# Dealing the tokens of a mixture of experts per sequence, and adding the experts' rows into the shared rows in DRAM

## The diff under test

1. Every expert gets a region of rows in a table `meta_d` in DRAM, prefilled with entries for padding. At each sequence's end VectorE picks out its experts (`choose`), TensorE ranks the tokens by 8 matmuls (`rank`) and VectorE makes positions and softmax weights (`allot`), in the slot after the one that has the logits of the sequence's last chunk. GpSimd writes the entries (token, token, weight) with 8 indirect DMAs a sequence, 4 behind the last step of each of two slots (`store_meta`). The one-hot matmuls and the dealing for all chunks go.
2. After phase 1 only the last sequence's entries and small tables (first row and expert of each tile) remain to be made.
3. SyncE loads each tile's gather indices and its scatter indices with weights from `meta_d`, a small DMA each, at an address it reads from SBUF.
4. VectorE multiplies each tile's weights by the expert's scale; the results are scattered with an adding DMA (`compute_op=ALU.add`) into `shared_d`. Each adding scatter waits for the one before to land. `picked_d` goes.
5. At the end `shared_d` is read, 0.5 MB a sequence, and normalised; the weighting on VectorE goes, and it takes half of the residual additions from GpSimd. The residual is loaded during the first 8 tiles; before, residual and shared rows were loaded ahead of the first tile.

```diff
+            sp.dma_start(meta_d, empty).then_inc(meta_empty, 16)
+            sp.dma_start(shared_d[TOKENS:, :], xf[0:P, :]).then_inc(meta_empty, 16)
...
+            sp.wait_ge(tables_ready, 2)
+            sp.wait_ge(meta_out, 128 * SEQS + 16)
...
+            def first_row(j):
+                return sp.value_load(start[0:1, bass.ds(j, 1)], min_val=0, max_val=META - P)
+
+            def gather_index(j, i):
+                at_j = bass.ds(first_row(j), C)
+                with nc.allow_non_contiguous_dma(reason="one index a row"):
+                    sp.dma_start(gidx[i % 4][:, :], meta_d[at_j, 0:1]).then_inc(gidx_in[i % 4], 16)
+
+            for j in range(4):
+                gather_index(j, j)
+
+            def tile_slot(j, i, m):
+                if has(j, 0):
+                    at_j = bass.ds(first_row(j), C)
+                    if not isinstance(j, int) or j >= 4:
+                        sp.wait_ge(added, 16 * (j - 3))
+                    with nc.allow_non_contiguous_dma(reason="an index and a weight a row"):
+                        sp.dma_start(sidx[i % 4][:, :], meta_d[at_j, 1:3]).then_inc(sidx_in[i % 4], 16)
+                if has(j, 4):
+                    sp.wait_ge(gathered[i % 4], 16 * (m + 1))
+                    gather_index(j + 4, i)
+                if isinstance(j, int) and j < SEQS:
+                    at_g = slice(j * 4 * C, (j + 1) * 4 * C)
+                    sp.dma_start(cx[:, j * 4:j * 4 + 4, :], res_d[at_g, :].rearrange(four, p=P)).then_inc(known_in, 16)
+
+            run_tiles(sp, tile_slot)
+            sp.wait_ge(added, 16 * TILES)
...
+            def rank(rb):
+
+                n, before, ones = CPS * EXPERTS, k16("before"), k16("ones")
+                pe.wait_ge(both_ready, rb + 1)
+                nc.tensor.matmul(A4[:, P:P + n], before, both[:, :], start=True, stop=False)
+                for i in range(1, CPS):
+                    nc.tensor.matmul(A4[:, P + i * EXPERTS:P + n], ones, both[:, 0:n - i * EXPERTS], start=False, stop=i == CPS - 1)
+                for i in range(CPS):
+                    last = nc.tensor.matmul(A4[:, P + n:P + n + EXPERTS], ones, both[:, i * EXPERTS:(i + 1) * EXPERTS],
+                                            start=i == 0, stop=i == CPS - 1)
+                last.then_inc(rank_ready, 1)
...
                             if c == 2:
                                 pe.wait_ge(exp_step, 6 * b + 1)
+                                if later(b):
+                                    pe.wait_ge(ranked, 2 * b + 1)
                             if isinstance(t, int) and t == 1:
...
+                        if later(b):
+                            rank(b - 1)
                     scores(0)
                     scores(1)
...
+            pe.wait_ge(decayed, 4 * CHUNKS)
+            rank(SEQS - 1)
             slot(SEQS, 2, {"ffn"})
 
-            for i in range(TOPK * CHUNKS):
-                pe.wait_ge(hot_ready, 2 * i + 2)
-                nc.tensor.matmul(A2[:, 0:2 * (TILES + 1)], hot_r[:, i % 4, :], hot_t[:, i % 4, :, :].rearrange("p a t -> p (a t)"),
-                                 start=i == 0, stop=i == TOPK * CHUNKS - 1).then_inc(hot_used, 1)
...
+            def choose(rb, last_chunk):
+
+                dve.wait_ge(top_step, 3 * last_chunk + 3)
+                nc.vector.tensor_tensor(pick[:, :, :, :].rearrange("p c k e -> p (c k) e"), k32("iota8").unsqueeze(1).broadcast_to(rows8),
+                                        top_i[:, :, :].rearrange("p c k -> p (c k)").unsqueeze(2).broadcast_to(rows8), ALU.is_equal)\
+                    .then_inc(picked, 1)
+                nc.vector.tensor_tensor(diff[:, :], top_v[:, :, 0], top_v[:, :, 1], ALU.subtract).then_inc(diff_ready, 1)
+                dve.wait_ge(picked, rb + 1)
+                nc.vector.tensor_tensor(both[:, :].rearrange("p (c e) -> p c e", e=EXPERTS), pick[:, :, 0, :], pick[:, :, 1, :],
...
+                                        ALU.add).then_inc(both_ready, 1)
+
+            def allot(rb):
+
+                n = CPS * EXPERTS
+                dve.wait_ge(rank_ready, rb + 1)
+                dve.wait_ge(ranked, 2 * rb + 1)
+                nc.vector.tensor_tensor(place_of[:, :, :], A4[:, P:P + n].rearrange("p (c e) -> p c e", e=EXPERTS),
+                                        base[:, :].unsqueeze(1).broadcast_to((P, CPS, EXPERTS)), ALU.add).then_inc(ranked, 1)
+                dve.wait_ge(ranked, 2 * rb + 2)
+                nc.vector.tensor_tensor(base[:, :], base[:, :], A4[:, P + n:P + n + EXPERTS], ALU.add).then_inc(ranked, 1)
+                nc.vector.tensor_tensor(prod[:, :, :, :], pick[:, :, :, :],
+                                        place_of[:, :, :].unsqueeze(2).broadcast_to((P, CPS, TOPK, EXPERTS)), ALU.mult).then_inc(spot_step, 1)
+                dve.wait_ge(meta_out, 128 * rb + 16)
+                dve.wait_ge(meta_step, 2 * rb + 1)
+                nc.vector.tensor_copy(meta[:, :, 0:2], token[:, :].unsqueeze(2).broadcast_to((P, CPS * TOPK, 2))).then_inc(meta_step, 1)
+                dve.wait_ge(spot_step, 2 * rb + 1)
+                nc.vector.tensor_reduce(spot[:, :], prod[:, :, :, :].rearrange("p c k e -> p (c k) e"), axis=X, op=ALU.add).then_inc(spot_step, 1)
+                dve.wait_ge(meta_step, 2 * rb + 2)
+                nc.vector.tensor_scalar(token[:, :], token[:, :], float(SEQ), None, ALU.add).then_inc(meta_step, 1)
+                dve.wait_ge(tanh_ready, rb + 1)
+                weights = meta[:, :, 2:3].bitcast(F32).rearrange("p (c k) o -> p c k o", k=TOPK)
+                for k, sign in ((0, 0.5), (1, -0.5)):
+                    nc.vector.tensor_scalar(weights[:, :, k, :], diff[:, :].unsqueeze(2), sign, 0.5, ALU.mult, ALU.add)
+                dve.wait_ge(spot_step, 2 * rb + 2)
+                nc.vector.tensor_copy(spot_i[:, :], spot[:, :]).then_inc(spots_ready, 1)
...
                     dve.wait_ge(top_step, 3 * uu + 2)
-                    nc.vector.tensor_copy(top_i[:, bass.ds(uu, 1), :], i8[:, 0:TOPK].unsqueeze(1)).then_inc(top_step, 1)
+                    nc.vector.tensor_copy(top_i[:, uc, :], i8[:, 0:TOPK]).then_inc(top_step, 1)
+                    if uc == CPS - 1:
+                        choose(ub, uu)
...
+                if "attend" in on and c == 2 and later(b):
+                    allot(b - 1)
...
+            allot(SEQS - 1)
+            piece_left()
...
+
+            def then(ins):
+
+                done[0] += 1
+                ins.then_inc(table_step, 1)
+                dve.wait_ge(table_step, done[0])
+
+            wide, eights = (P, TILES + 1, EXPERTS), (P, EXPERTS, EXPERTS)
+            tiles_f, until, gap, room = filled
+            dve.wait_ge(ranked, 2 * SEQS + 1)
+            then(nc.vector.scalar_tensor_tensor(filled_i[:, :], base[:, :], float(P - 1), k32("region"), ALU.add, ALU.subtract))
+            then(nc.vector.tensor_scalar(filled_i[:, :], filled_i[:, :], 7, None, ALU.logical_shift_right))
+            then(nc.vector.tensor_copy(tiles_f[:, :], filled_i[:, :]))
+            then(nc.vector.tensor_tensor(tri[:, :, :], k32("upto").rearrange("p (a b) -> p a b", b=EXPERTS),
+                                         tiles_f[:, :].unsqueeze(1).broadcast_to(eights), ALU.mult))
+            nc.vector.tensor_scalar(gap[:, :], tiles_f[:, :], -float(P), float(REGION), ALU.mult, ALU.add)
+            then(nc.vector.tensor_reduce(until[:, :], tri[:, :, :], axis=X, op=ALU.add))
+            then(nc.vector.tensor_tensor(passed_by[:, :, :], k32("iotat").unsqueeze(2).broadcast_to(wide),
+                                         until[:, :].unsqueeze(1).broadcast_to(wide), ALU.is_ge))
+            nc.vector.tensor_reduce(owner_f[:, :], passed_by[:, :, 0:EXPERTS - 1], axis=X, op=ALU.add)
+            then(nc.vector.tensor_tensor(gaps[:, :, :], passed_by[:, :, :], gap[:, :].unsqueeze(1).broadcast_to(wide), ALU.mult))
+            nc.vector.tensor_copy(owner[:, :], owner_f[:, :]).then_inc(tables_ready, 1)
+            then(nc.vector.tensor_reduce(start_f[:, :], gaps[:, :, :], axis=X, op=ALU.add))
+            nc.vector.scalar_tensor_tensor(start[:, :], k32("iotat"), float(P), start_f[:, :], ALU.mult, ALU.add).then_inc(tables_ready, 1)
             while left:
                 piece_left()
...
-            for i in range(TOPK * CHUNKS):
-                k, c = i % TOPK, i // TOPK
-                if i >= 4:
-                    dve.wait_ge(hot_used, i - 3)
-                nc.vector.tensor_scalar(hot_r[:, i % 4, :], k16("iota"), row_f[:, k, c:c + 1], None, ALU.is_equal).then_inc(hot_ready, 1)
-                nc.vector.scalar_tensor_tensor(hot_t[:, i % 4, :, :], k32("iotat").unsqueeze(1).broadcast_to((P, 2, TILES + 1)),
-                                               tile_f[:, k, c:c + 1], vals[:, c, k, :].unsqueeze(2).broadcast_to((P, 2, TILES + 1)),
-                                               ALU.is_equal, ALU.mult).then_inc(hot_ready, 1)
...
                     dve.wait_ge(ea_hi, j)
```

(137 more changed lines are left out.)

213 lines of the change are left out of this document (66 added, 147 removed).

## The program it belongs to

```python
x = x + layernorm(attention(layernorm(x)))       # linear attention, 16 heads, chunks of 128 tokens
x = x + layernorm(moe(layernorm(x)))

logits = h @ router_w                            # 8 experts
top_logits, top_indices = top_k(logits, 2)
scores = softmax(top_logits)
# each token goes to its two experts: f = h @ w1[e]; g, u = split(f); out = (silu(g) * u) @ w2[e]
combined = sum over the two of scores * out
shared = silu(h @ w_gate) * (h @ w_up) @ w_down
moe = combined + shared
```

## Baseline

| | |
|---|---|
| median of 3 runs | 1191.89 us (1191.23 to 1193.88) |
| profiled execution | 1193.81 us, its span 1192.0 us |
| busy PE / DVE / ACT / POOL | 79% / 64% / 47% / 50% of the span |
| PE busy in 300 to 600 us (phase 1) | 256.45 of 300 us; DVE 238.91, POOL 174.90 |
| PE busy in 740 to 780 us (dealing) | 25.63 of 40 us; DVE 38.22, POOL 0 |
| PE busy in 820 to 1000 us (tiles) | 180.00 of 180 us; DVE 70.77, POOL 94.57 |
| PE busy in 1150 to 1192 us (combining) | 0 of 42 us; DVE 29.66, POOL 30.91 |
| chain that ended last | PE 50%, DVE 21%, POOL 9%, issue 9%, ACT 6%, DMA 3% |

### One profiled run, no edit

The page is one execution under the profiler, slowest core; times in us unless marked ns, Lnnn a source line. Parts: engine busy times, 40 slices in busy tenths (PEclk is TensorE's granted clock), DMA queues, the critical chain, the costliest instruction groups (busy, mean ns, idle before and its releaser), DMA issues.

```text
span 1192.0 us, 27117 instructions
## 1 busy us (share of the span) xinstructions
PE 939.5 (79%) x7600; PEld 664.7 (56%) x7601; DVE 767.2 (64%) x1950; ACT 565.8 (47%) x1121; POOL 600.9 (50%) x912
## 2 busy tenths in 40 slices
PE   3367888988978888898888877649999999999600
PEld 1245666666766666666666655216666666666400
DVE  4857777787778777877877864933433334343296
ACT  4335555656556555565556543014444444444322
POOL 1155646656556565555566441024555555555267
PEclk8668999999999999999999999669999999999855
DMA  6011212212121111212112010074111111112172
GB/s 235 19 49 49 89 33 67 79 34 85 57 70 66 56 63 57 70 57 73 46 66 81 28 63 18 10 231 127 58 55 54 60 56 57 57 54 56 63 286 88
DMA packets 59196, 87.14 MB, mean 73 GB/s; under 512 B 6814, under 2 KB 46000, under 8 KB 59024
## 3 DMA queue, kind: packets, MB, share of 16 engines
q1 hardware_dynamic: 52336, 68.89, 17.5%
q0 software_dynamic: 6816, 17.71, 4.7%
HBM read 61.41 MB, written 26.08 MB: 73 GB/s over the span
## 4 chain that ended last, share of the span: by engine, by line
PE 50%; DVE 21%; POOL 9%; issue 9%; ACT 6%; DMA 3%; SPq 1%; POOLq 1%; DVEq 0%; ACTq 0%
PE bank L502 37%; PE bank L754 3%; PE bank L581 2%; PE bank L570 2%; DVE sd L1066 2%; PE bank L621 2%; DVE sg L1034 2%; DVE hot_t L1297 1%; DMA shared_d<-ysh 1%; DVE escale L1051 1%; POOL small L1432 1%; PE bank L731 1%; DVE aT L1025 1%; ACT cs L949 1%; POOL small L1429 1%
## 5 line engine op out<-in xcount | busy, mean ns | idle before, releaser
L502 PE MATMUL bank<-rT,wF 128*128 128x256 f16 x1536 | 191.2, 278 | 12.1 <-DVE sg L1034 7.9
L502 PE MATMUL bank<-w1s,eT 128*128 x852 | 197.8, 382 | 3.1 <-DVE eT L1323 3.1
L1333 DVE SCALAR_TENSOR_TENSOR eg<-bank,exp_scale,eg 128x512 f32<-128x512 f32 x71 | 53.3, 751 | 196.1 <-PE bank L502 196.1
L502 PEld LDWEIGHTS bank<-rT,wF 128*128 128x128 f16 x1536 | 149.1, 100 | 40.4 <-DVE sg L1034 11.7
L502 PEld LDWEIGHTS bank<-w1s,eT 128*128 128x128 f16 x852 | 83.9, 98 | 90.7 <-issue 6.6
L502 PE MATMUL bank<-w2s,eaT 128*128 x852 | 104.7, 273 | 0.6 <-issue 0.6
L1500 POOL DMA_INDIRECT picked_d<-res,sidx x71 | 71.7, 1010 | 66.1 <-POOL sidx L1496 61.7
L502 PE MATMUL bank<-wF,aT 128*128 128x256 f16 x768 | 88.9, 273 | 16.9 <-DVE aT L1025 16.9
L1473 POOL DMA_INDIRECT got<-rows_d,gidx x71 | 70.8, 997 | 58.8 <-POOL gidx L1469 57.1
L502 PE MATMUL bank<-wA,xT 128*128 128x512 f16 x384 | 95.0, 400 | 5.0 <-DVE wA L1009 5.0
L1066 DVE SCALAR_TENSOR_TENSOR sd<-bank,sc,c 128x512 f32<-128x512 f32 x128 | 91.2, 743 | 6.4 <-PE bank L570 3.6
(11 more groups left out here) (207 smaller groups left out, 1981.7 us busy)
## 6 DMA issues: line engine op xcount, KB each, us to landing
stage<-in_L_ffn_w SPq DMA_DIRECT2D x48, 512.0 KB, 3.4
w1s<-picked_d SPq DMA_DIRECT2D x8, 1024.0 KB, 10.8
xin<-in_L_attn_x SPq DMA_DIRECT2D x32, 128.0 KB, 2.1
res_d<-x SPq DMA_DIRECT2D x32, 128.0 KB, 1.7
rows_d<-rows SPq DMA_DIRECT2D x32, 128.0 KB, 1.8
shared_d<-ysh SPq DMA_DIRECT2D x32, 128.0 KB, 1.8
cx<-res_d SPq DMA_DIRECT2D x8, 512.0 KB, 8.4
cs<-shared_d SPq DMA_DIRECT2D x8, 512.0 KB, 9.0
```

The costliest lines, as they stand in the source:

```text
L502: last = nc.tensor.matmul(bank, left, right, start=i == 0, stop=i == len(steps) - 1)
L1333: nc.vector.scalar_tensor_tensor(eg[:, i % 2, :], (A1, A3)[i % 2][:, :], exp_scale[:, bass.ds(e, 1), 2:3].rearrange("p a b -> p (a b)"), e ...
```

## Measured

The kernel now needs 1.9% more time.

The changed kernel takes 1214.9 us (median of 4 runs, 1211.38 to 1220.74) against 1192.43 us before, a ratio of 1.0193 with a 95% interval of 1.0151 to 1.0235. It is slower by 22.5 us. The profiled execution is the slowest of the four (1220.74 us, span 1218.9 us), so its stretches come to some 6 us more than the median's.

A forecast was written before the change was run, and what follows sets the result against it. The prediction took VectorE's dealing to bound the kernel between the phases, VectorE's weighting the end and TensorE the tiles. Its sum was 28 + 18 - 33 = 13 us less, so 1179 us, range 1150 to 1212.

The forecast's parts named there:

- The gain between the phases: Between phase 1 and the tiles: VectorE's dealing of 56 us falls to some 28 us, 28 us less.
- The gain at the end: After the last scatter's start: without VectorE's weighting GpSimd limits, near 3.8 us a sequence; 21 us less, 18 after scatters.
- GpSimd's stores in phase 1: Four stores, 4 us, in two slots a sequence against 1.38 us free; some 1 us passed on in 14 slots.
- Picks, ranks and positions on TensorE and VectorE: In phase 1: about 13 small VectorE steps a sequence, TensorE's second score group waiting for most; 3 us in 7 sequences.
- phase 1's price: Loss put on phase 1 for GpSimd's stores, VectorE's steps and the table's prefill: 32 us.
- strongest way to the slower side: Phase 1 passes on nearly all added steps, 7 us a sequence (VectorE), 2 us in 14 GpSimd slots: 70 us, 1216 us.
- The adding scatter: At the end: the last three scatters, one behind the other, give back some 3 us of the gain.
- small loads: In the tiles, which stay bound by TensorE: small loads and early residual loads cost perhaps 1 us.
- the slow adding scatter as a way to the slower side: In phase 2: each scatter must land within a tile's time; a slow one would also make the kernel slower.

## Looking back

### Why the prediction was wrong

The forecast was 1179 us with a range of 1150 to 1212, faster with a chance of 0.62. The kernel takes 1214.9 us, slower by 1.9%. The main cause is GpSimd's order in phase 1: 56 indirect stores of the position table, four at the end of GpSimd's program in two slots of each of seven sequences, stand ahead of the next slot's normalisation, for which TensorE then waits. With these stores left out the kernel took 1166.7 us, 48 us less, and phase 1 was 50.4 us shorter; with three of each four moved forward to where GpSimd waits anyway, and nothing left out, it took 1175.8 us, 39 us less, and phase 1 was 46.3 us shorter. The moved kernel is faster than the one before by 1.4%.

- **The gain between the phases** was put at 28 us, because only one sequence is left to deal. Right in mechanism: from the last normalised rows to the first tile's product it took 69.8 us before and takes 38.4 us now, 31.4 us less. On the path that the prediction counted, from the sum of the picks to the first gathered rows, it is 31 us instead of 56, so 25 us; the other 6 us come ahead of it, since the last sequence's picks now stand right behind its logits (5.2 us from the last rows to the sum, before 11.4), which it did not count.
- **The gain at the end** was put at 21 us, because VectorE's weighting goes and GpSimd's 3.8 us a sequence sets the pace instead of 6.4. Right in mechanism, and a little low: a sequence takes 3.5 us, and from the last scatter's start to the end it takes 41.9 us instead of 67.4, 25.5 us less.
- **GpSimd's stores in phase 1** were the step that failed. The prediction saw the four stores and the 1.38 us of idle time in front of the next step, and then let only "some 1 us" of each of the 14 slots pass, 14 us in all. They lengthened phase 1 by 43 to 50 us, at least 3 us a slot. In the slot that was read closely the four stores take 4.9 us, not 4 (about 1 us each and 0.3 us between two of them), the normalisation's first step starts 3.96 us after its input, TensorE waits 2.23 us for it, and the 12 products behind the wait take 2.68 us instead of 1.47, in a stretch with a granted clock of 0.57. Not every slot pays both: the 12 products took longer than 1.47 us in 11 of the 14. Over phase 1, against the kernel without the stores, TensorE stood idle 30 us longer and was busy 20 us longer (604.1 against 583.8 us) with nearly the same work. The prediction had the place of the wait in its rows but no price for TensorE's clock, and took the rest for slack. TensorE had little: of the 3.96 us by which the normalisation started late, 2.23 us arrived at TensorE as a wait.
- **Picks, ranks and positions on TensorE and VectorE** were put at 3 us a sequence, 21 us, as the larger part of phase 1's price. Too high: with them left out the kernel took 1207.0 us, 8 us less; phase 1 was 2 to 9 us shorter, by which of two profiles of the changed phase 1 it is compared with.
- **Two sums of the prediction do not add up.** 14 us for GpSimd's slots and 21 us for VectorE's steps are 35, not the 32 put on phase 1 with the table's prefill included. And its strongest way to the slower side, 7 us a sequence from VectorE and 2 us in each of 14 slots from GpSimd, is 77 us, not 70. That way came near the 62.3 us that phase 1 grew by, but with the parts the wrong way round: GpSimd's was the larger.
- **The adding scatter** was put at 3 us at the end, and the tiles at perhaps 1 us for their small loads. It cost 21 us: with plain scatters in its place the kernel took 1193.4 us. An adding scatter occupies GpSimd for 1.58 us instead of 0.98, and chained one behind the other they start 4.4 to 4.6 us apart against 3.2 for plain ones. A tile's turn was 4.6 us (322.7 us for 70 tiles), so the chain had no reserve: it fell behind during the tiles, and the last scatter started 20.9 us after the last product where it had been 8.6. It also held up VectorE, which waited 107.5 us in 63 tiles for scatter indices that are loaded only when an earlier scatter has landed; with plain scatters there is no such wait, and the tiles take 323.0 us as before instead of 331.9. That this wait is what slowed the tiles' products was not shown separately. The prediction named the slow adding scatter as a way to the slower side, but gave it no time. The kernel chains the scatters because two tiles can hold the same token. The Trainium skill's page "DMA: Bandwidth & Descriptors" (Rules for kernel authors) says that an accumulate reads its destination and writes it later, and that another write that lands in between is lost. No run here shows that loss.

By the profiles, phase 1 grew by 62.3 us, the tiles with their last scatters by 21.5, and the two gains are 56.9 us: 26.9 us between the spans, 22.5 by the medians. Of phase 1's growth 50.4 us went when the stores were left out and 9.0 when the picks, ranks and positions were; these effects were measured one at a time and need not add exactly. Against the faster profile of the same phase 1 (778.7 us, in the run with plain scatters) the growth and each of the two are 7 us smaller. What is left of the growth, 3 to 10 us, was not traced to a cause.

### What to carry to other kernels

Work that is added to an engine off the critical path is cheap at a place in its program where that engine waits, and can be dear elsewhere: before adding instructions to an engine, find the next step behind them that another engine needs, and compare that step's slack, not the engine's idle share. GpSimd was busy 58% of the time in phase 1 of the kernel before, and the same stores lengthened phase 1 by 43 to 50 us at the end of the slot and by 4 us when three of each four stood some ten instructions earlier. And a chain of transfers, each waiting for the last to land, is a stage of the pipeline with its own turn: price it from issue to landing against the turn of the loop, look for every load that waits for the same landing, and count the backlog that is left when the loop ends.

### What the runs showed of the hardware

- In one slot, behind a wait of TensorE of 2.2 us, the granted clock was 0.57 from 475 to 479 us, and 12 products took 2.68 us instead of 1.47: the wait cost about half as much again. The same wait was followed by products at 1.47 us in 3 of the 14 slots. In the 600 us from 100 to 700 us of the span the mean granted clock was 0.95 after, 0.98 with the stores moved and 0.99 before.
- An indirect DMA of 128 rows occupies GpSimd for about 1.0 us whether a row has 16 bytes (the table's entries, 0.96 us) or 1,024 (the plain scatter, 0.98 us); the adding scatter of the same 1,024 bytes takes 1.58 us.
- The adding scatter landed later as well: behind its end GpSimd waited 3.0 us for the landing before it could start the next, behind a plain one 2.2 us.
